# More warm-up matmuls, a split first v load, and the first scores between two halves of v, in an attention and FFN layer on eight cores

**Trace summary.** How to read it: one execution, slowest core, us unless ns; L and a number is a source line. 1 busy time by engine, 2 the same in 40 slices (tenths; PEclk the granted TensorE clock), 3 DMA queues, 4 the chain that set the end, 5 groups by cost and what they waited for, 6 DMA issues and landing times.

```text
span 778.5 us, 13126 instructions; the slowest of 8 cores (775.2 to 778.5 us)
## 1 busy us (share of the span) xinstructions
PE 751.4 (97%) x4207; PEld 362.3 (47%) x4284; DVE 324.8 (42%) x624; ACT 335.7 (43%) x850; POOL 215.7 (28%) x395
## 2 busy tenths in 40 slices
PE   7999999999999997999999999999999999999996
PEld 2554555555555553444444444444444444444442
DVE  3675566666666667255054500145200253200333
ACT  5677767777777676422211143300234100334010
POOL 8254776666666666430000000000000000000000
PEclk8999999999999999999999999999999999999999
DMA  9998697678766579899812210012200022100021
GB/s 158 170 163 168 131 167 120 141 142 153 140 123 132 95 152 252 238 170 286 275 36 75 75 34 1 1 54 82 82 0 1 1 83 81 55 1 1 28 81 55
DMA packets 38226, 81.76 MB, mean 105 GB/s; under 512 B 12944, under 2 KB 13072, under 8 KB 37008
## 3 DMA queue, kind: packets, MB, share of 16 engines
q0 software_dynamic: 14688, 28.84, 25.4%
q1 hardware_dynamic: 23328, 51.55, 20.9%
q10 hardware_dynamic: 144, 0.52, 0.4%
HBM read 90.60 MB, written 30.41 MB: 155 GB/s over the span
## 4 chain that ended last, share of the span: by engine, by line
PE 92%; issue 2%; DVE 2%; ACT 2%; DMA 1%; DVEq 0%; ACTq 0%
PE b_ps L420 40%; PE sc_ps L420 31%; PE av_ps L420 10%; PE tr_ps L420 7%; PE tr_ps L583 3%; ACT pex L843 1%; DMA lc_sb<-lc 1%; DVE nm L952 0%; PE tr_ps L437 0%; ACT x1bf L818 0%; DVE pts L948 0%; DVE lamrow L967 0%; ACT vtok L875 0%; DVE lamq L972 0%; DVE bns L996 0%
## 5 line engine op out<-in xcount | busy, mean ns | idle before, releaser
L420 PE MATMUL sc_ps<-x1T,w1r 128*128 128x512 bf16 x749 | 167.5, 379 | 1.0
L838 ACT ACTIVATE hT<-sc_ps,cst_sb 128x512 bf16<-128x512 f32 x128 | 87.5, 687 | 173.3 <-PE sc_ps L420 173.2
L377 POOL TENSOR_SCALAR pex<-pex,rr 128x256 bf16<-128x256 bf16 x256 | 119.1, 480 | 107.1 <-DVE rr L925 106.6
L843 ACT ACTIVATE pex<-sc_ps,nm 128x256 bf16<-128x256 f32 x256 | 118.4, 489 | 18.5 <-DVE nm L952 17.0
L420 PE MATMUL b_ps<-xT,wqkvT 128*128 128x512 bf16 x510 | 120.7, 379 | 4.9 <-issue 4.6
L420 PEld LDWEIGHTS sc_ps<-x1T,w1r 128*128 128x128 bf16 x768 | 74.7, 98 | 89.2 <-issue 0.4
L420 PE MATMUL b_ps<-w2sb,hT 128*128 128x512 bf16 x502 | 111.3, 379 | 0.5
L1054 DVE SCALAR_TENSOR_TENSOR xres<-bbc,p,xres 128x1024 f32<-128x1024 f32 x16 | 20.5, 1279 | 155.1 <-ACT xres L887 155.1
L952 DVE TENSOR_REDUCE nm<-sc_ps 128x4 f32<-128x1024 f32 x64 | 74.9, 1211 | 11.3 <-PE sc_ps L420 10.9
L420 PEld LDWEIGHTS b_ps<-w2sb,hT 128*128 128x128 bf16 x512 | 50.2, 98 | 60.4
L420 PEld LDWEIGHTS b_ps<-xT,wqkvT 128*128 128x128 bf16 x512 | 48.4, 98 | 50.1 <-issue 1.9
(11 more groups left out here) (110 smaller groups left out, 612.4 us busy)
## 6 DMA issues: line engine op xcount, KB each, us to landing
w1img<-w POOLq DMA_DIRECT2D x32, 256.0 KB, 5.5
xres<-z1d SPq DMA_DIRECT2D x16, 512.0 KB, 3.3
out<-xres SPq DMA_DIRECT2D x32, 256.0 KB, 2.2
w1r<-w1img SPq DMA_DIRECT2D x3, 2048.0 KB, 19.4
xring<-x SPq DMA_DIRECT2D x10, 512.0 KB, 5.6
z1d<-xring SPq DMA_DIRECT2D x10, 512.0 KB, 5.1
w2img<-w POOLq DMA_DIRECT2D x20, 256.0 KB, 5.2
w2sb<-w2img SPq DMA_DIRECT2D x5, 1024.0 KB, 14.4
```

The costliest lines, as they stand in the source:

```text
L377: k = e.tensor_scalar(q, q, rr[:, (u % 2) * 4 + j:(u % 2) * 4 + j + 1], 1.0, ALU.mult, ALU.mult)
L420: return e.matmul(out, lhsT, rhs, start=start, stop=stop, skip_group_check=True)
L838: e.activation(hT[:, f * 512:f * 512 + 512], sc_ps[:, (n % 4) * 512:(n % 4) * 512 + 512], AF.Gelu, bias=cst[:, f:f + 1], scale=1.0).then_i ...
L843: return e.activation(pex[:, (u % 4) * 1024 + j * 256:(u % 4) * 1024 + j * 256 + 256], sc_ps[:, (u % 2) * 1024 + j * 256:(u % 2) * 1024 + ...
```

**Timings so far.**

| what | value |
|---|---|
| time before, median | 780.84 us |
| the profiled execution: its own time, span of its slowest core (6) | 780.0 us, 778.5 us |
| spans of cores 1, 3, 5, 6 (mean granted clock) | 778.1, 778.3, 778.5, 778.5 us (0.994 to 0.995) |
| spans of cores 0, 2, 4, 7 (mean granted clock) | 775.7, 775.6, 775.5, 775.2 us (0.997 to 0.999) |
| PE busy, share of the span | 751.4 us, 97% |
| granted clock, core 6, 9.5 to 12.0 us and 12.0 to 16.3 us | 0.50 and 0.62 |
| granted clock, core 0, each 2 us from 0 to 18 us | 1.00 |
| core 6's PE idle longer than 1 us | 3.7 (waits for ACT h), 2.0 (first instruction), 1.4, 1.1 and 1.1 us |
| DMA share, core 6, 20.0 to 64.0 us | 1.05 to 1.09 |
| `lc_sb` from issue to landing, core 6 | 7.3 us |

**Reference program.**

```python
# x: (8, 2048, 1024); 16 heads of 64, 8 chunks of 256 tokens
qkv = x @ Wqkv.T;  q, k, v = split(qkv)
lam = sigmoid(relu(log(pos + 1) @ Wl1.T + bl1) @ Wl2.T + bl2).T    # one factor per head and key
scores = einsum('bhnqd,bhnkd->bhnqk', qc, kc) * dh**-0.5 * lam     # inside each chunk
x = layernorm(x + einsum(softmax(scores), vc) @ Wout.T + bout)
y = gelu(x @ W1[7] + b1[7]) @ W2[7] + b2[7]
x = layernorm(x + y * softmax(x @ Wr.T)[:, 7])
```

**Change tried.** The zeros become 26 before the first `lam_unit` and 5 after it; `lam_unit(2)` moves behind `q(2, 3)`. ScalarE does its four Ln before any Relu. The image of the first two v weights is laid out in column blocks of 128. The first block pair is loaded in two halves with a semaphore each. `first_v(0)` computes the first 128 columns of v for all four token tiles, the scores of pair 0 follow, then `first_v(1)`: 64 matmuls of 128 columns in the place of 32 of 256. Of `sel` only the first 128 columns load at once; the rest, the identity and `cst` are asked for after the first v half has landed, and the rest of `sel` is waited for ahead of pair 1.

```diff
--- before.py
+++ after.py
@@ -34,7 +34,7 @@
     "h_mm", "gelu", "y_mm", "z2", "rt_mm", "rt_sb", "rtt_mm", "rsm", "rex", "p7", "nmr",
     "x1t0", "x1t1", "x1id", "xb2", "bn2", "mv2", "lnv2", "rs2", "nrm2",
 ) + tuple(f"wq{j}" for j in range(8)) + tuple(f"wk{j}" for j in range(8)) \
-  + tuple(f"wv{n}" for n in range(4)) + tuple(f"wo{n}" for n in range(4)) \
+  + ("wv0b", "c_sel2") + tuple(f"wv{n}" for n in range(4)) + tuple(f"wo{n}" for n in range(4)) \
   + tuple(f"xt{b}{n}" for b in range(2) for n in range(4)) \
   + tuple(f"xs{n}" for n in range(2)) \
   + tuple(f"xr_in{i}" for i in range(6)) + tuple(f"z_st{i}" for i in range(6)) \
@@ -222,7 +222,9 @@
     def sync_program(e):
         e.dma_start(lc[:, :], lc_d.ap()).then_inc(sem["lc"], 16)
         xs_load(e, 0)
-        e.dma_start(sel[:, :], sel_d.ap()).then_inc(sem["c_sel"], 16)
+        e.dma_start(sel[:, 0:128], bass.AP(sel_d, 0, [[1024, 128], [1, 128]])).then_inc(sem["c_sel"], 16)
+        e.wait_ge(sem["wv0"], 16)
+        e.dma_start(sel[:, 128:1024], bass.AP(sel_d, 128, [[1024, 128], [1, 896]])).then_inc(sem["c_sel2"], 16)
         e.dma_start(identbf[:, :], ident_bf_d.ap()).then_inc(sem["c_id"], 16)
         e.dma_start(cst[:, :], cst_d.ap()).then_inc(sem["cst"], 16)
         for step in range(36):
@@ -329,6 +331,10 @@
         e.dma_start(wqkvT[:, 16384 + n * 2048:16384 + n * 2048 + 2048],
                     bass.AP(wv_d, n * 128 * 2048, [[2048, 128], [1, 2048]])).then_inc(sem[f"wv{n}"], 16)
 
+    def wv0_load(e, wh):
+        e.dma_start(wqkvT[:, 16384 + wh * 1024:16384 + wh * 1024 + 1024],
+                    bass.AP(wv_d, wh * 1024, [[2048, 128], [1, 1024]])).then_inc(sem["wv0b" if wh else "wv0"], 16)
+
     def wo_load(e, n):
         e.dma_start(woT[:, n * 2048:n * 2048 + 2048],
                     bass.AP(wo_d, n * 128 * 2048, [[2048, 128], [1, 2048]])).then_inc(sem[f"wo{n}"], 16)
@@ -340,7 +346,8 @@
         xt_load(e, 0, 2)
         wk_load(e, 0)
         xt_load(e, 0, 3)
-        wv_load(e, 0)
+        wv0_load(e, 0)
+        wv0_load(e, 1)
         wq_load(e, 1)
         wk_load(e, 1)
         wv_load(e, 1)
@@ -481,17 +488,17 @@
                 return i
 
             e.wait_ge(sem["warm"], 1)
-            zeros(10)
+            zeros(26)
             e.wait_ge(sem["lc"], 16)
             lam_unit(0)
-            zeros(14)
+            zeros(5)
             e.wait_ge(sem["wq0"], 16)
             e.wait_ge(sem["x0c"], 1)
             q(0, 1)
             lam_unit(1)
-            lam_unit(2)
             e.wait_ge(sem["x0c"], 2)
             q(2, 3)
+            lam_unit(2)
             xt_ready(0, 2)
             q(4, 5)
             lam_unit(3)
@@ -517,28 +524,40 @@
         def v_unit(m):
             s, r = divmod(m, 8)
             hv, tt = divmod(r, 4)
-            if m != 1:
-                b6_bank(("v", m))
+            b6_bank(("v", m))
             if m < 4:
-                bank = y_ps[0] if m == 1 else b6_ps
-
-                a, half = divmod(m, 2)
-                e.wait_ge(sem[f"wv{a}"], 16)
+
+                half = m % 2
+                e.wait_ge(sem["wv1"], 16)
                 for t2 in range(2):
                     for cc in range(8):
-                        o = 16384 + a * 2048 + cc * 256
-                        i = mm(bank[:, t2 * 256:t2 * 256 + 256], xT_at(0, cc, (2 * half + t2) * 128, 128),
-                               wqkvT[:, o:o + 256], cc == 0, cc == 7)
+                        i = mm(b6_ps[:, t2 * 256:t2 * 256 + 256], xT_at(0, cc, (2 * half + t2) * 128, 128),
+                               ap(wqkvT, 24576, 128, 0, 18432 + cc * 128, (1024, 2), (1, 128)), cc == 0, cc == 7)
             else:
                 for cc in range(8):
                     if s and r == 0 and cc % 2 == 0:
                         xt_ready(s, cc // 2)
                     if m == 4 and cc % 4 == 0:
                         e.wait_ge(sem[f"wv{2 + cc // 4}"], 16)
-                    wv = ap(wqkvT, 24576, 128, 0, 16384 + cc * 256, (2048, 2), (1, 256)) if hv == 0 else \
+                    wv = ap(wqkvT, 24576, 128, 0, 16384 + cc * 128, (1024, 4), (1, 128)) if hv == 0 else \
                         wqkvT[:, 20480 + cc * 512:20480 + cc * 512 + 512]
                     i = mm(b6_ps[:, :], xT_at(s, cc, tt * 128, 128), wv, cc == 0, cc == 7)
-            i.then_inc(sem["v1_mm" if m == 1 else "b6_mm"], 1)
+            i.then_inc(sem["b6_mm"], 1)
+
+        def first_v(wh):
+
+            e.wait_ge(sem["wv0b" if wh else "wv0"], 16)
+            if wh == 0:
+                b6_bank(("v", 0))
+            for half in range(2):
+                bank = y_ps[0] if half else b6_ps
+                for t2 in range(2):
+                    for cc in range(8):
+                        o = 16384 + wh * 1024 + cc * 128
+                        i = mm(bank[:, t2 * 256 + wh * 128:t2 * 256 + wh * 128 + 128], xT_at(0, cc, (2 * half + t2) * 128, 128),
+                               wqkvT[:, o:o + 128], cc == 0, cc == 7)
+                if wh:
+                    i.then_inc(sem["v1_mm" if half else "b6_mm"], 1)
 
         def wo_unit(w):
             s, r = divmod(w, 8)
@@ -664,6 +683,8 @@
             b7_bank(("l", g))
             if p == 0:
                 e.wait_ge(sem["lsplit"], 5 * s + 5)
+            if g == 1:
+                e.wait_ge(sem["c_sel2"], 16)
             mm(b7_ps[:, :], sel[:, p * 128:p * 128 + 128], lamq[:, s * 512:s * 512 + 512], True, True).then_inc(sem["b7_mm"], 1)
 
         first_qk()
@@ -673,7 +694,7 @@
             u = i - 2
             if i == 64:
                 p_transpose(u - 2)
-            if 0 <= u < NU and not odd:
+            if 2 <= u < NU and not odd:
                 score_pair(u // 2)
             first = odd and i not in WO_BY_HS and i - 1 not in X1_BY_HS
             if first and 0 <= u - 2 < NU:
@@ -684,8 +705,10 @@
                 q_unit(g)
             if odd:
                 if g == 0:
-                    v_unit(0)
-                if g + 1 < NP:
+                    first_v(0)
+                    score_pair(0)
+                    first_v(1)
+                elif g + 1 < NP:
                     v_unit(g + 1)
             if i == 66:
                 wo_unit(WO_BY_HS[i])
@@ -732,13 +755,11 @@
         e.wait_ge(sem["ln_set"], 1)
         e.wait_ge(sem["iota"], 1)
         e.activation(h1[:, 0:512], iota[:, :], AF.Ln, bias=posb[0:64, 0:1], scale=1.0).then_inc(sem["logpos"], 1)
-        e.wait_ge(sem["lc"], 16)
-        e.wait_ge(sem["logpos"], 1)
-        e.activation(h1[:, 0:512], h1[:, 0:512], AF.Relu, bias=bl1col, scale=wl1col).then_inc(sem["h1"], 1)
         for s in range(1, 4):
             e.activation(h1[:, s * 512:s * 512 + 512], iota[:, :], AF.Ln, bias=posb[0:64, s:s + 1], scale=1.0).then_inc(sem["logpos"], 1)
+        e.wait_ge(sem["lc"], 16)
         e.wait_ge(sem["logpos"], 4)
-        for s in range(1, 4):
+        for s in range(4):
             e.activation(h1[:, s * 512:s * 512 + 512], h1[:, s * 512:s * 512 + 512], AF.Relu,
                          bias=bl1col, scale=wl1col).then_inc(sem["h1"], 1)
         for s in range(4):
@@ -1122,7 +1143,7 @@
     common = {
         "wqk": np.ascontiguousarray(wqkv[:2 * C].reshape(16, 128, 8, 128).transpose(0, 3, 2, 1).reshape(16, 128, 1024)),
         "wv": np.ascontiguousarray(np.concatenate([
-            wqkv[2 * C:2 * C + 512].reshape(2, 256, 8, 128).transpose(0, 3, 2, 1).reshape(2, 128, 2048),
+            wqkv[2 * C:2 * C + 512].reshape(2, 2, 128, 8, 128).transpose(0, 4, 1, 3, 2).reshape(2, 128, 2048),
             wqkv[2 * C + 512:].reshape(512, 2, 4, 128).transpose(1, 3, 2, 0).reshape(2, 128, 2048)], axis=0)),
         "wo": np.ascontiguousarray(wout.reshape(2, 512, 2, 4, 128).transpose(0, 2, 4, 3, 1).reshape(4, 128, 2048)),
         "bout": np.ascontiguousarray(np.asarray(L0_attn_bout, np.float32)),
```

**Effect.** The kernel needs nearly the same time, 0.49% more.

The changed kernel takes 783.34 us (median, 783.04 to 783.91), the kernel before 779.42 us in the same set of runs (779.04 to 780.84). Executions of over 820 us, in which the cores of one die were recorded at a lower clock, are left out of every median and ratio from here on (one of five of the kernel before in this set, six of 26 beside the experiments). The 780.84 us ahead of the prediction was the middle one of three executions, and 1.4 us above the median here. The ratio is 1.0049, 95% interval 1.0035 to 1.0064: slower by about 3.8 us, above the forecast range of 773.5 to 779.0. The profiled execution took 783.32 us, with a span of 781.8 us on core 3.

What follows compares the result with a forecast made beforehand. The prediction took TensorE, busy 97% of the span, to bound the kernel. It summed 2.7 + 2.5 - 1.1 + 0.8 = 4.9 us off 780.8, forecasting 775.9 us, range 773.5 to 779.0.

Steps and rivals of the forecast that it cites:

- the way to a slower result: Ahead of pair 1: the rest of sel lands late in full DMA queues, TensorE waits several microseconds, kernel takes 782 us.
- The warm-up: Start of TensorE: 26 zeros bridge the wait for lc, core 6 starts like core 0, 2.7 us off the slowest core.
- The earlier v stage: First v weights, awaited until 20.65 us on core 0: half the load begins v about 2.5 us earlier, near 18 us.
- The narrower matmuls: First v: 64 matmuls of 128 columns at 76 ns need 4.9 us where 32 of 256 took 3.8: 1.1 us lost.
- The small waits of the first pairs: TensorE's waits for softmax in the first pairs: earlier scores relative to the v work remove some 0.8 us.
- nothing later waits for weights: After the start: no later work waits for weights, so the summed gain of 4.9 us should reach the kernel's end.

**Why the prediction was wrong.**

**The cause of the loss.** The rest of `sel`, the 224 KB with which a matmul brings the head factors of pair 1 and the later pairs to all partitions, is asked for only once the first v half has landed, and 9.0 us pass until it is there on core 3 (9.5 and 8.0 us on cores 0 and 6). TensorE wants it at 23.7 us, waits for 4.60 us and then works through q and k of pair 1 at half clock, 5.91 us in the place of 3.62. With these late loads alone on the kernel before, the time was 782.67 us (ratio 1.0050, that of the whole change 1.0049). With the rest of `sel` moved ahead of that wait and all else kept, it was 776.96 us (0.9976). The narrow v matmuls, the moved scores and the late loads of the identity and `cst` are thereby cleared: they are all in the kernel that was faster.

**The step that failed: "half the load, with three transfers moved behind it, should let that stage begin about 2.5 us earlier".** It counted what the moved transfers free and not when they themselves arrive. That price lay open in the loads of `sel` on core 6 of the kernel before (in the view of that tile):

```profile
L225 SPq DMA_DIRECT2D sel<-csel x1: 424/424/424, 2.0 to 2.0; - x1
...
DMA to landing us min/median/max: 9.8/9.8/9.8
```

Added to a landing of the first v half near 18 us, 9.8 us give 27.8 us for a matmul that by the prediction's own terms (4.9 us of v and 0.6 us of scores) was wanted near 23.5 us. The prediction named this wait as the way to a slower result, at 782 us, but left it out of its sum, and its range ended at 779.0; a wait whose two ends can be worked out from rows belongs in the sum. The sum also started from 780.84 us, where the kernel before took 779.42 us beside the changed one, so even with every term right it would have come out 1.4 us high.

**The clock behind the wait** was left out even there: those 782 us held the wait alone. Filling 3.6 us of the wait with matmuls that compute nothing useful kept the clock at 1.00 and brought q and k of pair 1 from 5.91 to 3.61 us; the kernel took 781.16 us (ratio 1.0031), still slower than before. The intervals of that ratio and of 1.0049 overlap, so the size of this part rests on the traces, 2.3 us on core 3, and on the lowest mean clock of a core, which rose from 0.993 to 0.997 or more in every execution. The wait is the larger part: with those matmuls in it, and so at full clock, the kernel still took 4.2 us more than with `sel` early.

**The warm-up (predicted 2.7 us off the slowest core).** The mechanism was right: no idle time, a clock of 1.00, and the first lam unit at 1.03 us in the place of 1.86. The size was off. Alone it brought 0.8 us at the medians (778.15 us against 778.97 us, ratio 0.9981 to 1.0001), which the interval doesn't part from none. The 2.7 us were the gap between two cores of one execution of the kernel before, in which four cores had a mean clock of 0.994 or 0.995 and the slowest spanned 778.5 us. In 20 further executions that span was 777.4 us in the median, and only four of them had a core at 0.995 or less; with the warm-up alone it was 776.6 us. Each core then waits for the first v weights, so that an early start gains no more than the next operand allows: in the slowest of ten executions core 4 waited for 2.43 us, its clock fell to 0.60, and its v units took 1.7 us more.

**The earlier v stage (predicted 2.5 us against core 0).** It began at 18.7 to 19.9 us over the eight cores, in the place of 20.65 us on core 0 before: 0.7 to 1.9 us. On cores 3 and 7 the weights of the first half still set that start (0.47 and 1.01 us of wait); on the other six it was ScalarE's copy of q of pair 0, so TensorE's own work ahead of it.

**The narrower matmuls (predicted 1.1 us lost): 0.1 us lost.** On core 3 a group of 16 with 128 columns starts at 19.30 us and the next at 20.19 us, 0.89/16 = 55.6 ns each. From start to start the first two groups take 1.88 us there, and the last two 1.80 us in the kernel with `sel` early, together 3.7 us, where 32 of 256 columns took 24.23 - 20.65 = 3.6 us on core 0 before. The 76 ns were the busy time of the transposes over their count, and they run in groups of 8: one such group is busy for 0.61 us, but the work behind it starts 0.45 us after it, 56 ns per matmul. "TensorE: Matmul & The Clock Gate" of the Trainium skill (Wait — 56ns, not 53.3ns?) has 55.6 ns from start to start for 128 columns at the full clock; the trace agrees, with 55.6 ns on core 3.

**The small waits of the first pairs (predicted 0.8 us gained).** In the kernel with `sel` early, the wait for `pts` (the softmax results, transposed) stayed at the 0.84 us of the kernel before on core 3, though the scores of pair 0 ran at 21.70 us. On cores 0 and 4 it shrank to 0.19 us or went, while a wait of 0.49 and 0.61 us for the next v weights came in its place. So "nothing later waits for weights" failed on these two cores.

**What held.** The gain of the start does reach the end. In the profiled execution of the kernel with `sel` early, core 6 starts the scores of pair 1 at 29.91 us in the place of 33.21, 3.3 us sooner, and its span is 775.5 us in the place of 778.5. The 2.0 us between the medians (776.96 and 778.97 us) are that version's whole gain, where the sum had promised 4.9. Beside the warm-up alone (778.15 us) it gains 1.2 us, where the sum had 2.5 - 1.1 + 0.8 = 2.2 us for the other terms.

**What to carry to other kernels.**

Moving a load back frees bandwidth for what stays ahead of it, and starts a clock for the load itself: take its issue-to-landing time from a row with the queues as full as they will be, add it to the new issue time, and compare that with when its reader will come, which is now earlier as well. Where TensorE will wait for some microseconds, price the work behind the wait at half clock too, at least as the upper of two figures. Read a core's late start from more than one execution before it is priced. And read the time per matmul from start to start of long groups, not from busy time over count in short ones.

**What was not expected of the hardware.**

A transfer asked for on SyncE's queue while GpSimd's queue kept the 16 engines full moved no packet for about 3 us and took 9.0 us for 224 KB on core 3; it wasn't tried what another queue or another size of the loads ahead would change, so the cause of those 3 us stays open. After a stretch of continuous matmuls, idle times of 3.3 to 4.6 us were followed by 5.0 to 6.1 us for q and k of pair 1 on cores 0, 3 and 6 of the changed kernel (2.7 us by 5.3 us on core 5), and on core 4 of the kernel with the warm-up alone 2.4 us of idle time were enough for the clock to fall. But on core 6 of the kernel with the late loads alone, 3.4 us of idle time ahead of pair 1 left q and k at 3.61 us. So the length of the wait alone doesn't tell whether the clock falls.
